# Attention values of an audio tower: float32 products in four column strips in place of a 16-bit split

## The chip, the cores and the metric

One Trainium2 chip, one of its NeuronCores. A core has a matrix engine (PE, TensorE), a vector engine (DVE, VectorE), an activation engine (ACT, ScalarE), a general one (POOL, GpSimd) and a queue for transfers (SP, SyncE), each with its own instruction stream, tied to the others by semaphores. Matrix products land in PSUM banks of 512 float32 columns by 128 partitions. The metric is device microseconds of one execution, lower is better.

## The reference, cut to what matters

Sixteen batches of 128 tokens with 256 features come out of a convolution and projection. Then one attention layer (16 heads of 16 values each) and one layer of 8 experts:

```python
h = tok(x)                                     # (16, 128, 256)
scores = einsum('bhqd,bhkd->bhqk', q, k) * scale
scores = where(causal, scores, -inf)
att = softmax(scores, axis=-1)
y = einsum('bhqk,bhkd->bhqd', att, v)          # 16 heads, 16 values each
h = h + y.transpose(0, 2, 1, 3).reshape(b, t, c) @ Wc
h = h + experts(layernorm(h))                  # top 512 tokens of each expert
```

The change touches the two lines after the softmax's exponential: the product of the exponentials with v, the division by their sum, and the layout in which the result meets Wc.

## The kernel before, in words

The program is written engine by engine, each engine's order by hand. Attention runs over the batches b = 0 to 15. `step` on PE, DVE and ACT does batch b's scores, the front (projections, rope, splits, transposes) of b + 1 and the tail (values, division, output projection) of b - 1. The step of b = 0 has no tail, that of b = 15 no front; after it comes the tail of batch 15 by itself, then the second normalisation, the router, the selection of tokens and the experts.

PE's order in a step (L553): `scores_for_max` half 0, `xhat_t`, `scores_for_max` half 1, `values` half 0, `qk`, `v`, `max_t`, `values` half 1, `scores_t` half 0 and 1, `yn_t`, `qk_t`, `out_proj`. A half is 8 heads.

Scores are made twice. The first time with queries on the partitions (L482, L484), for DVE's row maximum (L778). The maxima are split in two 16-bit parts (L786, L788), transposed by `max_t` (L491), copied by ACT (L1114), and taken off the second, transposed scores inside the product (L505). The exponentials come out with keys on the partitions.

The values are computed in float16 with the exponentials as weights. ACT computes the exponential into float16 for the first half (`exp_high`, L1119) and again into float32 `pT` (L1125); for the second half DVE casts `pT` (`high_p`, L772). POOL subtracts to get the low part (`low_p`, L345), except the very last half, where DVE does. v is split likewise (`high_v` on ACT, `low_v` on DVE, L755), with a column of ones (value 64) as 17th so that the product also gives the sum. Each head takes three matmuls of 17 moving columns (L518 to L520) into its 32 columns of `tail`, queries on the partitions. `divide` on DVE takes the reciprocal of 16 sums (L793) and multiplies (L796). `yn_t` transposes the result with two PE transposes (L527), ACT copies it (`save_ynT`), and `out_proj` (L533) multiplies with Wc into `tail`'s second half, where `add_attention` (L801) reads it.

DVE's order in a step (L809): `row_max` 0, `high_p`, `low_xT`, `row_max` 1, `split_max`, `rope` (L734 to L740), `divide`, `split_qk` (L746 to L751), `low_v`, `norm1`, `stats`, `save_qkT` (L764, L766), `add_attention`. `qk_t` on PE (L470) waits for the last split of `split_qk`, and `save_qkT` for `qk_t`. The next step's scores wait for `save_qkT`. ACT's order: `high_xT`, `save_qk` (L1088), `save_mT`, `high_v`, `high_q`, `exp_high`, `exp` 0, `save_ynT`, `save_kT`, `exp` 1.

Of the kernel before, what the change touches and what calls it, by code (L numbers as in the profile page):

```python
# [21 lines left out]
F32 = mybir.dt.float32  # L22
F16 = mybir.dt.float16
# [31 lines left out]
LIFT = 7.0  # L55
# [4 lines left out]
def at(base, n):  # L60

    return max(base + n, 0) if isinstance(base, int) else base + n if n else base


def build(nc, a, out, table):
    with ExitStack() as ctx:  # L66
        def sb(name, shape, dt=F32):
            return ctx.enter_context(nc.sbuf_tensor(name, shape, dt))

        def sem(name):  # L70
            return ctx.enter_context(nc.semaphore(name))
# [59 lines left out]
        vv = [sb(f"vv{i}", [P, 2, H, DH + 1], F16) for i in range(2)]  # L131
# [39 lines left out]
        hot_lo = [ph[:, i] for i in range(2)]  # L171
# [64 lines left out]
        v_hi = sem("v_hi")  # L236
        v_lo = sem("v_lo")
# [17 lines left out]
        ynT_ready = sem("ynT_ready")  # L255
        ynT_saved = sem("ynT_saved")
# [50 lines left out]
        p_hi = [sem("p_hi_lo"), sem("p_hi_hi")]  # L307
        p_lo = [sem("p_lo_lo"), sem("p_lo_hi")]
# [30 lines left out]

        def low_p(e, b, half):  # L340

            e.wait_ge(p_hi[half], at(b, 1))
            e.wait_ge(exp_done[half], at(b, 1))
            h = slice(8 * half, 8 * half + 8)
            e.tensor_tensor(ph[:, 1, h, :], pT[:, h, :], ph[:, 0, h, :], ALU.subtract).then_inc(p_lo[half], 1)  # L345
# [58 lines left out]
        def _(pe):  # L404
# [54 lines left out]
            def v(b):  # L459
                pe.wait_ge(v_lo, b)  # L460
                project(v_ps[:, 0:C], b, slice(2 * C, 3 * C)).then_inc(v_ready, 1)
# [61 lines left out]
            def yn_t(b):  # L523
                pe.wait_ge(yn_ready, at(b, 1))
                ynf = flat(yn[:, :, :])
                for k in range(CT):
                    x = tr(tail[:, k * P:(k + 1) * P], ynf[:, k * P:(k + 1) * P], ident[:, :])  # L527
                x.then_inc(ynT_ready, 1)

            def out_proj(b):  # L530
                pe.wait_ge(ynT_saved, at(b, 1))
                for k in range(CT):
                    x = mm(tail[:, C:2 * C], ynT[:, k, :], wc[:, k, :], start=k == 0, stop=k == CT - 1)  # L533
                x.then_inc(attn_ready, 1)
# [18 lines left out]
            def step(b, p, has_front=True, has_tail=True):  # L553
                n, o = at(b, 1), at(b, -1)
                scores_for_max(b, p, 0)
                if has_front:
                    xhat_t(n)
                scores_for_max(b, p, 1)
                if has_tail:
                    values(o, 1 - p, 0)  # L560
                if has_front:
                    qk(n)
                if has_front:
                    v(n)
# [5 lines left out]
                if has_tail:  # L570
                    yn_t(o)
                if has_front:
                    qk_t(n)
                if has_tail:
                    out_proj(o)
# [15 lines left out]
            yn_t(NB - 1)  # L591
# [99 lines left out]
        def _(ve):  # L691
# [61 lines left out]
            def low_v(b, p):  # L753
                ve.wait_ge(v_hi, at(b, 1))
                tt(vv[p][:, 1, :, 0:DH], v_ps[:, 0:C].rearrange("p (h d) -> p h d", d=DH), vv[p][:, 0, :, 0:DH],  # L755
                   ALU.subtract).then_inc(v_lo, 1)

# [9 lines left out]

            def high_p(b):

                ve.wait_ge(exp_done[1], at(b, 1))  # L770
                ve.wait_ge(pv_done[1], b)
                cp(ph[:, 0, H // 2:, :], pT[:, H // 2:, :]).then_inc(p_hi[1], 1)  # L772
# [17 lines left out]
            def divide(b):  # L790
                ve.wait_ge(pv_done[1], at(b, 1))
                y = tail[:, :].rearrange("q (h d) -> q h d", h=H)
                ve.reciprocal(rden[:, :], y[:, :, DH]).then_inc(s_rden, 1)  # L793
                ve.wait_ge(s_rden, at(b, 1))
                ve.wait_ge(ynT_ready, b)
                tt(yn[:, :, :], y[:, :, 0:DH], rden[:, :].unsqueeze(2).to_broadcast([P, H, DH]),  # L796
                   ALU.mult).then_inc(yn_ready, 1)

            def add_attention(b):
                ve.wait_ge(attn_ready, at(b, 1))  # L800
                tt(feat(b), tail[:, C:2 * C], feat(b), ALU.add).then_inc(h2_ready, 1)  # L801
# [7 lines left out]
            def step(b, p, has_front=True, has_tail=True, has_next=True, has_stats=True):  # L809
                n, o = at(b, 1), at(b, -1)  # L810
                row_max(b, 0)
                if has_tail:
                    high_p(o)
                if has_front:
                    low_xT(n)
                row_max(b, 1)
                split_max(b)
                if has_front:
                    rope(n)
                if has_tail:  # L820
                    divide(o)
                if has_front:
                    split_qk(n)
                    low_v(n, 1 - p)
# [40 lines left out]
            ve.wait_ge(zeroed, 2)  # L865
            rope(0)
            split_qk(0)
            low_v(0, 0)
# [25 lines left out]
            high_p(NB - 1)  # L894
            low_p(ve, NB - 1, 1)
# [179 lines left out]
        def _(sc):  # L1075
# [40 lines left out]
            def exp_high(b):  # L1116
                sc.wait_ge(T_ready[0], at(b, 1))
                sc.wait_ge(pv_done[0], b)
                sc.activation(flat(ph[:, 0, 0:H // 2, :]), ring[0][:, :], ACT.Exp,  # L1119
                              bias=lift[:, :]).then_inc(p_hi[0], 1)  # L1120
# [7 lines left out]
            def save_ynT(b):  # L1128
                sc.wait_ge(ynT_ready, at(b, 1))
                sc.wait_ge(attn_ready, b)  # L1130
                copy(flat(ynT[:, :, :]), tail[:, 0:C]).then_inc(ynT_saved, 1)
# [21 lines left out]
            def step(b, p, has_front=True, has_tail=True):  # L1153
# [6 lines left out]
                if has_front:  # L1160
                    high_v(n, 1 - p)
                    high_q(n)
                exp_high(b)
                exp(b, 0)
                if has_tail:
                    save_ynT(o)
# [18 lines left out]
            sc.wait_ge(zeroed, 2)  # L1185
            save_qk(0)
            high_v(0, 0)
# [10 lines left out]
            save_ynT(NB - 1)  # L1198
# [42 lines left out]
        def _(gp):  # L1241
# [23 lines left out]
            for i in range(2):  # L1265
                gp.memset(vv[i][:, :, :, :], 0.0)
            gp.memset(flat(parts[:, :, :]).bitcast(F32), 0.0)
# [4 lines left out]
            gp.memset(lift[:, :], LIFT)  # L1272
            gp.memset(ones_bf[:, :], 1.0).then_inc(zeroed, 1)
            gp.wait_ge(zeroed, 1)
            for i in range(2):
                x = gp.memset(vv[i][:, 0, :, DH], VSCALE)
            x.then_inc(zeroed, 1)
# [100 lines left out]
```

## Time and profile before

| what | value |
|---|---|
| times of three runs | 512.79, 512.39, 515.2 us (median 512.79) |
| span of the profiled execution | 511.0 us, 10737 instructions |
| PE busy | 401.2 us, 79% |
| DVE busy | 366.2 us, 72% |
| ACT busy | 243.1 us, 48% |
| POOL busy | 210.1 us, 41% |
| attention loop | about 54 to 242 us |

The profile is of one execution. Its time as a whole is the span plus a little around it; the median of the runs is 1.8 us above the span. The busy time of an engine is a sum over the whole program; which engine sets the end differs from stage to stage and is read from the timeline.

### The profile page before, as it was taken

To read this page: it belongs to the slowest core of one execution; us is meant where nothing else is said; L and a number is where in the kernel's file an instruction comes from. 1 tells how busy PE (TensorE), PEld (TensorE's weight loads), DVE (VectorE), ACT (ScalarE), POOL (GpSimd) and SP (SyncE) were. 2 spreads that over 40 slices of the span, in tenths; PEclk is the share of its full clock that TensorE was granted. 3 is DMA by queue.
4 is the path that set the end of the run, shared out by engine and by line. 5 is a ranking of instruction groups with operands and counts; after the bars stand their busy time and mean duration, and the time that the engine had idled before them with its cause. 6 is when DMAs were issued, how large, how long until landed. Compare 5 with 4: busy or idle time off the path is not lost. (4 is left out here: it accounts for less than half of the span.)

```text
span 511.0 us, 10737 instructions
## 1 busy us (share of the span) xinstructions
PE 401.2 (79%) x3946; PEld 282.8 (55%) x3946; DVE 366.2 (72%) x803; ACT 243.1 (48%) x395; POOL 210.1 (41%) x160
## 2 busy tenths in 40 slices
PE   1294889999999999977723303999999999998993
PEld 1262666667776666765522201575666758484763
DVE  0194789998989999987888884486867777675641
ACT  1182366555666555543330000849484665849450
POOL 3006043343334344331890044064838374653613
PEclk9999799999999999986655555999999999999997
DMA  4565000000000000000005006035537281726303
GB/s 135 186 203 165 2 1 12 22 10 10 10 10 10 20 11 10 12 12 12 11 1 170 1 21 218 12 84 165 140 110 196 57 243 22 227 41 208 39 4 42
DMA packets 27966, 36.61 MB, mean 72 GB/s; under 512 B 3443, under 2 KB 24564, under 8 KB 27764
## 3 DMA queue, kind: packets, MB, share of 16 engines
q1 hardware_dynamic: 21794, 27.71, 16.7%
q0 software_dynamic: 6144, 8.52, 9.2%
q8 instruction: 18, 0.29, 0.2%
q14 instruction: 10, 0.08, 0.0%
HBM read 27.77 MB, written 8.45 MB: 71 GB/s over the span
## 5 line engine op out<-in xcount | busy, mean ns | idle before, releaser
L345 POOL TENSOR_TENSOR ph<-pT,ph 128x1024 f16<-128x1024 f32 x31 | 65.9, 2126 | 119.6 <-ACT pT L1125 89.1
L1255 POOL DMA_INDIRECT out<-parts,token_of x32 | 71.1, 2223 | 83.2 <-DVE parts L1047 81.1
L647 PE MATMUL ring<-kT,wh 128*128 128x512 f16 x384 | 87.1, 386 | 1.4 <-DVE kT L1031 1.4
L1213 ACT ACTIVATE xwin<-ring,b1e 128x512 f16<-128x512 f32 x64 | 44.0, 687 | 59.3 <-PE ring L647 57.9
L1036 DVE TENSOR_TENSOR xwin<-pT,xwin 128x512 f16<-128x512 f32 x64 | 43.9, 691 | 38.1 <-ACT pT L1218 38.1
L647 PEld LDWEIGHTS ring<-kT,wh 128*128 128x128 f16 x384 | 37.5, 99 | 45.5 <-issue 2.6
L1248 POOL DMA_INDIRECT got<-token_rows,token_of x32 | 35.7, 1115 | 45.9 <-issue 45.3
L1218 ACT ACTIVATE pT<-ring,b1e 128x512 f32<-128x512 f32 x64 | 43.5, 679 | 0.0
L666 PE MATMUL ring<-wh,xwin 128*128 128x256 f16 x384 | 43.2, 273 | 0.0
L778 DVE TENSOR_REDUCE negmax<-ring 128x8 f32<-128x1024 f32 x32 | 39.1, 1221 | 1.4 <-PE ring L484 1.4
L666 PEld LDWEIGHTS ring<-wh,xwin 128*128 128x128 f16 x384 | 37.5, 98 | 4.4
L840 DVE SCALAR_TENSOR_TENSOR wh<-stage,wh 128x1024 f16<-128x1024 f32 x32 | 38.7, 1217 | 0.7
L1125 ACT ACTIVATE pT<-ring,lift 128x1024 f32<-128x1024 f32 x32 | 35.3, 1103 | 0.0
L1077 ACT ACTIVATE kT<-v_ps 128x512 f16<-128x512 f32 x8 | 4.8, 597 | 56.6 <-PE v_ps L635 56.6
L1145 ACT ACTIVATE wh<-stage 128x1024 f16<-128x1024 f32 x32 | 31.2, 1058 | 0.0
L611 PE MATMUL front<-reach,ones_bf 128*128 128x56 bf16 x160 | 10.9, 228 | 22.4 <-DVE reach L948 22.4
L482 PE MATMUL ring<-kT,qT 128*128 128x256 f16 x128 | 25.3, 280 | 2.4 <-DVE qT L766 2.1
L502 PE MATMUL ring<-qT,kT 128*128 128x128 f16 x256 | 25.7, 225 | 0.4 <-ACT mT L1077 0.4
L505 PE MATMUL ring<-mT,pick 128*128 128x128 bf16 x256 | 25.8, 225 | 0.0
L507 PE MATMUL ring<-mask_kq,ident_bf 128*128 128x512 bf16 x64 | 25.3, 396 | 0.0
L1088 ACT ACTIVATE qk<-qk_ps 128x256 f32<-128x256 f32 x16 | 6.1, 383 | 40.3 <-PE qk_ps L450 40.3
L484 PE MATMUL ring<-mask_qk,ident_bf 128*128 128x512 bf16 x64 | 25.1, 392 | 0.0
(202 smaller groups left out, 939.8 us busy)
## 6 DMA issues: line engine op xcount, KB each, us to landing
stage<-in_w SPq DMA_DIRECT2D x16, 1024.0 KB, 6.6
stage<-in_wdT SPq DMA_DIRECT2D x3, 1024.0 KB, 21.4
token_rows<-rows SPq DMA_DIRECT2D x1, 2112.0 KB, 7.9
out<-resid SPq DMA_DIRECT2D x16, 128.0 KB, 1.7
b<-in_b SPq DMA_DIRECT2D x1, 1024.0 KB, 5.3
xwin<-in_xwin SPq DMA_DIRECT2D x1, 736.0 KB
got<-token_rows,token_of POOLq DMA_INDIRECT x32, 3.7
out<-parts,token_of POOLq DMA_INDIRECT x32, 4.6
```

The source lines that it names most:

```text
L345: e.tensor_tensor(ph[:, 1, h, :], pT[:, h, :], ph[:, 0, h, :], ALU.subtract).then_inc(p_lo[half], 1)
L647: x = mm(o, W1[p][i][:, k, f * P:(f + 1) * P], gT[j][:, k, :], start=n == 0, stop=n == len(split_terms) - 1)
L666: x = mm(o, hid[i][:, f, t * P:(t + 1) * P], W2[p][j][:, f, :], start=n == 0, stop=n == len(terms) - 1)
L778: ve.tensor_reduce(negmax[:, 8 * half:8 * half + 8], ring[half][:, :].rearrange("q (h k) -> q h k", h=8), AX.X, ALU.max, negate=True).then ...
L840: x = ve.scalar_tensor_tensor(lo, src, WSCALE, hi, ALU.mult, ALU.subtract)
L1036: tt(hid[1][:, f, :], relu[:, f % 4, :], hid[0][:, f, :], ALU.subtract).then_inc(hid_lo, 1)
L1125: sc.activation(flat(pT[:, 8 * half:8 * half + 8, :]), ring[half][:, :], ACT.Exp, bias=lift[:, :]).then_inc(exp_done[half], 1)
L1145: sc.activation(hi, src, ACT.Copy, scale=WSCALE).then_inc(wsplit_hi, 1)
L1213: sc.activation(hid[0][:, f, :], h1, ACT.Relu, bias=bias, scale=1.0 / WSCALE).then_inc(hid_hi, 1)
L1218: sc.activation(relu[:, f % 4, :], h1, ACT.Relu, bias=bias, scale=1.0 / WSCALE).then_inc(relu_done, 1)
L1248: gp.indirect_dma_start(got[p][:, t, :], None, table, bass.IndirectOffsetOnAxis(ap=token_of[:, e, t:t + 1], axis=0)).then_inc(got_in, 16)
L1255: gp.indirect_dma_start(out_rows, bass.IndirectOffsetOnAxis(ap=token_of[:, e, t:t + 1], axis=0), contrib[:, t, :], None, compute_op=ALU.ad ...
```

## The change

The exponentials and v stay in float32. The roles swap: v (with zeros around it) is the weight, 32 columns for a pair of heads, and the exponentials of one head are the 128 moving columns. Heads 2i and 2i + 1 of a pair i go to the same 32 output partitions: the even head's weight is its 16 values and 16 zeros, the odd one's 16 zeros and 16 values, and the two accumulate. The four pairs of a half go to four strips of 32 array columns, at output partitions 0, 32, 64 and 96. The same is done with a weight of ones (64 and zeros), so that `tail` columns 256 to 511 hold each value's sum, repeated for 16 partitions. The result is features by queries, which is the layout that `out_proj` wants.

So a half has 16 float32 matmuls instead of 24 float16 ones; `divide` takes the reciprocal of 256 columns instead of 16 and writes `ynT` directly; `yn_t`, `save_ynT`, `exp_high`, `high_p`, `low_p`, `low_v` and the constant added in the exponential are gone; `high_v` is now `save_v` into float32; POOL has no work in the loop. `out_proj` writes into the unused half of `v_ps`. The tile that the experts use for one-hot lists is now a separate one, `hot`, and the v tiles lie in it.

```diff
-        vv = [sb(f"vv{i}", [P, 2, H, DH + 1], F16) for i in range(2)]
+        ones_v = sb("ones_v", [P, 4, DH])
-        ph = sb("ph", [P, 2, H, P], F16)
-        lift = sb("lift", [P, 1])
-        rden = sb("rden", [P, H])
-        yn = sb("yn", [P, H, DH])
+        hot = sb("hot", [P, 2, NB, P], F16)
+        vv = [hot[:, i, 0:NB // 2].rearrange("p b q -> p (b q)").bitcast(F32).rearrange("p (i j d) -> p i j d", j=4, d=DH)
+              for i in range(2)]
+        rden = sb("rden", [P, CT, P])
...
             def values(b, p, half):
-                pe.wait_ge(p_lo[half], at(b, 1))
-                pe.wait_ge(v_lo, at(b, 1))
+                pe.wait_ge(exp_done[half], at(b, 1))
+                pe.wait_ge(v_saved, at(b, 1))
+                if not half:
+                    pe.wait_ge(yn_ready, b)
+                for odd in range(2):
+                    for ones in range(2):
+                        o = tail[:, ones * C + half * P:ones * C + (half + 1) * P]
+                        for i in range(4):
+                            w = ones_v[:, 2 * odd:2 * odd + 2, :] if ones else vv[p][:, 4 * half + i, 2 * odd:2 * odd + 2, :]
+                            x = mm(o[32 * i:32 * i + 32, :], w.rearrange("p j d -> p (j d)"),
+                                   pT[:, 8 * half + 2 * i + odd, :], start=not odd and not ones, stop=odd == 1,
+                                   skip_group_check=True)
+                x.then_inc(pv_done[half], 1)
+
+            def out_proj(b):
+                pe.wait_ge(yn_ready, at(b, 1))
                 pe.wait_ge(h2_ready, b)
-                for h in range(8 * half, 8 * half + 8):
-                    o = tail[:, 32 * h:32 * h + DH + 1]
-                    mm(o, ph[:, 0, h, :], vv[p][:, 0, h, :], start=True, stop=False)
-                    mm(o, ph[:, 0, h, :], vv[p][:, 1, h, :], start=False, stop=False)
-                    x = mm(o, ph[:, 1, h, :], vv[p][:, 0, h, :], start=False, stop=True)
-                x.then_inc(pv_done[half], 1)
...
-                    x = mm(tail[:, C:2 * C], ynT[:, k, :], wc[:, k, :], start=k == 0, stop=k == CT - 1)
+                    x = mm(v_ps[:, C:2 * C], ynT[:, k, :], wc[:, k, :], start=k == 0, stop=k == CT - 1)
...
             def divide(b):
+                ve.wait_ge(pv_done[0], at(b, 1))
                 ve.wait_ge(pv_done[1], at(b, 1))
-                y = tail[:, :].rearrange("q (h d) -> q h d", h=H)
-                ve.reciprocal(rden[:, :], y[:, :, DH]).then_inc(s_rden, 1)
+                ve.reciprocal(flat(rden[:, :, :]), tail[:, C:2 * C]).then_inc(s_rden, 1)
                 ve.wait_ge(s_rden, at(b, 1))
-                ve.wait_ge(ynT_ready, b)
-                tt(yn[:, :, :], y[:, :, 0:DH], rden[:, :].unsqueeze(2).to_broadcast([P, H, DH]),
-                   ALU.mult).then_inc(yn_ready, 1)
+                ve.wait_ge(attn_ready, b)
+                tt(flat(ynT[:, :, :]), tail[:, 0:C], flat(rden[:, :, :]), ALU.mult).then_inc(yn_ready, 1)
...
-            def high_v(b, p):
+            def save_v(b, p):
                 sc.wait_ge(v_ready, at(b, 1))
                 sc.wait_ge(pv_done[1], at(b, -1))
-                copy(vv[p][:, 0, :, 0:DH], v_ps[:, 0:C].rearrange("p (h d) -> p h d", d=DH)).then_inc(v_hi, 1)
+                copy(vv[p][:, :, 0::3, :], v_ps[:, 0:C].rearrange("p (i j d) -> p i j d", j=2, d=DH)).then_inc(v_saved, 1)
...
             def exp(b, half):
                 sc.wait_ge(T_ready[half], at(b, 1))
-                sc.wait_ge(p_lo[half], b)
-                sc.activation(flat(pT[:, 8 * half:8 * half + 8, :]), ring[half][:, :], ACT.Exp,
-                              bias=lift[:, :]).then_inc(exp_done[half], 1)
+                sc.wait_ge(pv_done[half], b)
+                sc.activation(flat(pT[:, 8 * half:8 * half + 8, :]), ring[half][:, :],
+                              ACT.Exp).then_inc(exp_done[half], 1)
...
-            with gp.Fori(0, NB - 1) as b:
-                low_p(gp, b, 0)
-                low_p(gp, b, 1)
-            low_p(gp, NB - 1, 0)
```

## Rows read from the trace of the kernel before

**Rows 1.** The page's first part: busy us (share of the span) and instructions of each engine.

```profile
PE 401.2 (79%) x3946; PEld 282.8 (55%) x3946; DVE 366.2 (72%) x803; ACT 243.1 (48%) x395; POOL 210.1 (41%) x160
```

**Rows 2.** Busy by stretch: us, engines busy (x instructions), PE's granted clock, DMA share, GB/s.

```profile
118.00:130.00 12.00, 11.41 (x149) 8.54 (x147) 10.86 (x29) 7.34 (x13) 4.25 (x2) 1.00 0.03 11
...
225.00:240.00 15.00, 10.50 (x121) 8.26 (x122) 12.05 (x45) 4.17 (x6) 2.84 (x2) 0.62 0.03 10
```

**Rows 3.** DVE's timeline in one step: start us, us, engine, line, out<-in [idle before].

```profile
121.94 1.23 DVE L778 TENSOR_REDUCE negmax<-ring 128x8 f32<-128x1024 f32 x1
...
125.31 0.68 DVE L786 CAST mst<-negmax 128x16 bf16<-128x16 f32 x1
...
126.12 0.42 DVE L734 TENSOR_TENSOR rot<-qk_ps,cos_t 128x256 f32<-128x256 f32 x1
...
127.38 0.25 DVE L793 RECIPROCAL rden<-tail 128x16 f32<-128x16 f32 x1
127.67 0.42 DVE L796 TENSOR_TENSOR yn<-tail,rden 128x256 f32<-128x256 f32 x1
...
128.67 0.42 DVE L751 TENSOR_TENSOR parts<-qk,parts 128x256 f16<-128x256 f32 x1
...
133.02 1.23 DVE L778 TENSOR_REDUCE negmax<-ring 128x8 f32<-128x1024 f32 x1
```

**Rows 4.** PE's timeline in the same step.

```profile
123.01 0.17 PE L518 MATMUL tail<-vv,ph 128*128 128x17 f16 x1
...
123.62 1.46 PE L450 MATMUL qk_ps<-wqkv,xT 128*128 128x512 f16 x6
...
124.91 0.82 PE L450 MATMUL v_ps<-wqkv,xT 128*128 128x256 f16 x6
...
126.26 0.23 PE L491 MATMUL front<-ident_bf,mst 128*128 128x128 bf16 x1 [0.53 <-DVE mst L788]
...
126.97 0.38 PE L502 MATMUL ring<-qT,kT 128*128 128x128 f16 x4
...
129.83 0.61 PE L470 MATMUL front<-ident_h,parts 128*128 128x128 f16 x8
```

**Rows 5.** POOL and ACT in the same step.

```profile
123.84 2.12 POOL L345 TENSOR_TENSOR ph<-pT,ph 128x1024 f16<-128x1024 f32 x1 [2.05 <-DVE ph L772]
...
125.11 0.38 ACT L1088 ACTIVATE qk<-qk_ps 128x256 f32<-128x256 f32 x1 [2.48 <-PE qk_ps L450]
```

**Rows 6.** Groups by form (busy us, mean ns), and three lines' durations (ns min/median/max).

```profile
L450 PE MATMUL v_ps<-wqkv,xT 128*128 128x256 f16 x96 | 13.1, 273 | 0.0
...
L788 DVE TENSOR_TENSOR mst<-negmax,mst 128x16 bf16<-128x16 f32 x16 | 2.8, 175 | 0.6
...
L533 PE MATMUL tail<-wc,ynT x64: 378/380/636, 75.5 to 241.4; 128*128 128x256 f32 x64
L793 DVE RECIPROCAL rden<-tail x16: 250/251/258, 72.0 to 237.8; 128x16 f32<-128x16 f32 x16
L786 DVE CAST mst<-negmax x16: 175/679/1005, 59.6 to 224.7; 128x16 bf16<-128x16 f32 x16
```

**Rows 7.** Timeline of the last step and the tail of batch 15, PE and DVE.

```profile
221.69 1.23 DVE L778 TENSOR_REDUCE negmax<-ring 128x8 f32<-128x1024 f32 x1
...
226.01 0.29 PE L491 MATMUL front<-ident_bf,mst 128*128 128x128 bf16 x1 [2.65 <-DVE mst L788]
...
226.78 0.59 PE L502 MATMUL ring<-qT,kT 128*128 128x128 f16 x4
...
227.26 0.42 DVE L796 TENSOR_TENSOR yn<-tail,rden 128x256 f32<-128x256 f32 x1
...
231.85 0.49 PE L527 MATMUL tail<-ident,yn 128*128 128x128 f32 x2
...
231.89 2.06 DVE L337 TENSOR_TENSOR rstd<-rstd,newton 128x14 f32<-128x14 f32 x1
...
238.39 0.73 DVE L724 TENSOR_SCALAR x<-resid,mv,rstd 128x256 f32<-128x256 f32 x2
```

More of the change, by code:

```diff
@@ L54 @@
 VSCALE = 64.0
-LIFT = 7.0
 WSCALE = 64.0
@@ L170, in build @@
         hot_hi = [sb(f"hot_hi{i}", [P, NB, ST], F16) for i in range(2)]
-        hot_lo = [ph[:, i] for i in range(2)]
+        hot_lo = [hot[:, i] for i in range(2)]
         token_of = sb("token_of", [P, E, ST], U32)
@@ L235, in build @@
         qkc_saved = sem("qkc_saved")
-        v_hi = sem("v_hi")
-        v_lo = sem("v_lo")
+        v_saved = sem("v_saved")
         s_rot1 = sem("s_rot1")
@@ L338, in inverse_roots @@
                 e.wait_ge(done, first + 4 * n + 6)
[L340 to L345, printed above, removed]
         out_rows = out.rearrange("b t c -> (b t) c")
@@ L459, in v @@
             def v(b):
-                pe.wait_ge(v_lo, b)
+                pe.wait_ge(v_saved, b)
                 project(v_ps[:, 0:C], b, slice(2 * C, 3 * C)).then_inc(v_ready, 1)
@@ L512, in values @@
             def values(b, p, half):
-                pe.wait_ge(p_lo[half], at(b, 1))
-                pe.wait_ge(v_lo, at(b, 1))
-                pe.wait_ge(h2_ready, b)
-                for h in range(8 * half, 8 * half + 8):
-                    o = tail[:, 32 * h:32 * h + DH + 1]
-                    mm(o, ph[:, 0, h, :], vv[p][:, 0, h, :], start=True, stop=False)
-                    mm(o, ph[:, 0, h, :], vv[p][:, 1, h, :], start=False, stop=False)
-                    x = mm(o, ph[:, 1, h, :], vv[p][:, 0, h, :], start=False, stop=True)
-                x.then_inc(pv_done[half], 1)
-            def yn_t(b):
-                pe.wait_ge(yn_ready, at(b, 1))
-                ynf = flat(yn[:, :, :])
-                for k in range(CT):
[L527 to L532, printed above, removed]
-                    x = mm(tail[:, C:2 * C], ynT[:, k, :], wc[:, k, :], start=k == 0, stop=k == CT - 1)
+                pe.wait_ge(exp_done[half], at(b, 1))
[13 more added lines that the diff above has]
+                pe.wait_ge(yn_ready, at(b, 1))
+                pe.wait_ge(h2_ready, b)
+                for k in range(CT):
+                    x = mm(v_ps[:, C:2 * C], ynT[:, k, :], wc[:, k, :], start=k == 0, stop=k == CT - 1)
                 x.then_inc(attn_ready, 1)
@@ L590, in _ @@
             values(NB - 1, 1, 1)
-            yn_t(NB - 1)
             x2_t(0, 0)
@@ L790, in divide @@
             def divide(b):
+                ve.wait_ge(pv_done[0], at(b, 1))
                 ve.wait_ge(pv_done[1], at(b, 1))
-                y = tail[:, :].rearrange("q (h d) -> q h d", h=H)
-                ve.reciprocal(rden[:, :], y[:, :, DH]).then_inc(s_rden, 1)
+                ve.reciprocal(flat(rden[:, :, :]), tail[:, C:2 * C]).then_inc(s_rden, 1)
                 ve.wait_ge(s_rden, at(b, 1))
-                ve.wait_ge(ynT_ready, b)
-                tt(yn[:, :, :], y[:, :, 0:DH], rden[:, :].unsqueeze(2).to_broadcast([P, H, DH]),
-                   ALU.mult).then_inc(yn_ready, 1)
+                ve.wait_ge(attn_ready, b)
+                tt(flat(ynT[:, :, :]), tail[:, 0:C], flat(rden[:, :, :]), ALU.mult).then_inc(yn_ready, 1)
             def add_attention(b):
                 ve.wait_ge(attn_ready, at(b, 1))
-                tt(feat(b), tail[:, C:2 * C], feat(b), ALU.add).then_inc(h2_ready, 1)
+                tt(feat(b), v_ps[:, C:2 * C], feat(b), ALU.add).then_inc(h2_ready, 1)
             def early_roots():
@@ L823, in step @@
                     split_qk(n)
-                    low_v(n, 1 - p)
                 if has_next:
@@ L864, in _ @@
             ve.wait_ge(ld_const, 16 * 14)
-            ve.wait_ge(zeroed, 2)
+            ve.wait_ge(zeroed, 1)
             rope(0)
             split_qk(0)
-            low_v(0, 0)
             save_qkT(0, 0)
@@ L1114, in save_mT @@
                 copy(mT[:, :], mT_ps).then_inc(mT_saved, 1)
[L1116 to L1120, printed above, removed]
             def exp(b, half):
                 sc.wait_ge(T_ready[half], at(b, 1))
-                sc.wait_ge(p_lo[half], b)
-                sc.activation(flat(pT[:, 8 * half:8 * half + 8, :]), ring[half][:, :], ACT.Exp,
-                              bias=lift[:, :]).then_inc(exp_done[half], 1)
[L1128 to L1131, printed above, removed]
+                sc.wait_ge(pv_done[half], b)
+                sc.activation(flat(pT[:, 8 * half:8 * half + 8, :]), ring[half][:, :],
+                              ACT.Exp).then_inc(exp_done[half], 1)
             def high_x2T(g, p):
@@ L1160, in step @@
                 if has_front:
-                    high_v(n, 1 - p)
+                    save_v(n, 1 - p)
                     high_q(n)
-                exp_high(b)
                 exp(b, 0)
-                if has_tail:
-                    save_ynT(o)
                 if has_front:
@@ L1184, in _ @@
             high_xT(0)
-            sc.wait_ge(zeroed, 2)
+            sc.wait_ge(zeroed, 1)
             save_qk(0)
-            high_v(0, 0)
+            save_v(0, 0)
             high_q(0)
@@ L1197, in _ @@
             step(NB - 1, 1, has_front=False)
-            save_ynT(NB - 1)
             high_x2T(0, 0)
@@ L1266, in _ @@
                 gp.memset(vv[i][:, :, :, :], 0.0)
+            gp.memset(ones_v[:, 1:3, :], 0.0)
+            gp.memset(ones_v[:, 0, :], VSCALE)
+            gp.memset(ones_v[:, 3, :], VSCALE)
             gp.memset(flat(parts[:, :, :]).bitcast(F32), 0.0)
@@ L1271, in _ @@
             gp.memset(spare_ve[:, :], 0.0)
-            gp.memset(lift[:, :], LIFT)
             gp.memset(ones_bf[:, :], 1.0).then_inc(zeroed, 1)
[L1274 to L1277, printed above, removed]
             gp.wait_ge(first_stats, 1)
```

18 lines of the change are left out of this document (removed).

## The prediction

> **What bounds the kernel now.** I read the page's busy shares first [rows 1]: PE is busy 79% of the span and DVE 72%, so neither decides over the whole of it. The change lies in the attention loop alone (about 54 to 242 us), so I read the stretches next [rows 2]: inside the loop PE is busy 11.41 and DVE 10.86 of 12 us, both nearly full, at the full granted clock; around the last step PE's clock is 0.62. Then the timeline of one step, engine by engine [rows 3, 4]. A step lasts from one first row maximum on DVE to the next, 121.94 to 133.02: 11.08 us. It happens 14 times with all its parts (b = 1 to 14).
>
> In that step, counting from 121.94: DVE does its two maxima and a split and frees the max transpose, which PE starts at 4.32 (126.26). PE then does the second half of the old values (0.61, start of the next group less start of this), the 12 score groups and the two transposes of the attention rows from 5.03 to 7.89 (2.64 and 0.22, as the two stream like two float16 matmuls 0.11 apart), and then the q/k transpose. From that start to the next maximum it is 3.19 us (transposes, copies by DVE, first scores). 4.32 + 0.71 + 2.64 + 0.22 + 3.19 = 11.08. So the loop is one closed chain DVE, PE, DVE, PE. Ahead of the max transpose PE has slack: the v product starts at 124.91, its six matmuls are 0.11 apart, so PE is free at 3.63 and waits 0.69 for DVE.
>
> **What the change removes.** Per step: DVE's cast of half the exponentials (0.68), its low part of v (0.42), ACT's extra exponential (1.11) and copy (0.38), POOL's two subtractions (2.12 each), PE's two row transposes (0.22). Of these the DVE cast and the PE transposes lie on the chain. There is a hidden one: the 16-element cast of the maxima takes 679 ns in the median but 175 at least [rows 6], and where it takes 0.68 it ends at 125.99, with POOL's subtraction, which ran from 123.84 to 125.96 [rows 3, 5]. With POOL gone it should take 0.175. DVE's way to the max transpose shrinks by 0.60 and 0.50, from 4.32 to 3.2. The removed ACT work was beside; ACT is busy 7.34 of 12 us [rows 2], and the second exponential still stands behind the kT copies. POOL's memsets at the start trade one for another: zero, under the loading. DMAs and the expert part are untouched.
>
> **What it adds on PE (call it X for each half of a batch).** Before, a half is 24 matmuls of 17 columns, 25 ns apart: 0.61. After, a half is 8 heads times (value, ones) = 16 float32 matmuls with 128 moving columns. The nearest rows are the output projection and the v product [rows 6]. In float16, 17 columns take 0.17 us and 256 take 0.273, so 0.42 ns a column over a fixed part. A float32 matmul is two records (64 for 32), and one with 256 columns takes 380 ns, 107 more than in float16: it streams its columns twice. A record with 128 columns then streams like a float16 matmul of 256, whose spacing is 0.11, and one product is 0.22. No row shows four strips at work, so I bound X. One strip after another: 16 x 0.22 = 3.5. All four strips at once: 4 rounds x 0.22 plus 0.1 for entering and leaving = 1.0. I take a value between, because the two records of a product use the same strip and come in order: the second waits for the first, and only the next strip's first record can run beside it, so a product costs 0.11: 16 x 0.11 + 0.15 = 1.9.
>
> The Trainium skill (TensorE: Matmul & The Clock Gate, Part 3: Packing small matmuls) reports three matmuls in three column strips together at 2.38 times the speed of one after another, and that matmuls start in order. No row here shows it. At that ratio an estimate of X would be 1.5 and the time about 533; with strips fully side by side it is the rival of 519 below.
>
> **What it adds on DVE (call it R).** The reciprocal grows from 16 to 256 elements. An ordinary two-operand operation takes 175 ns at 16 elements [rows 6] and 0.42 us at 256 (the multiply in [rows 3]): 1.03 ns each, 158 fixed. The reciprocal takes 251 at 16. Either the 76 more are fixed, then R = 0.42 + 0.08 = 0.50; or they are per element: (251 - 158) / 16 = 5.8 ns, then R = 0.158 + 256 x 0.0058 = 1.65. With no fixed part it would be 4.0. I take 1.65, since the cast of 16 elements and the subtraction of 16 both take 175 and only this operation stands out; a fixed part is as good an explanation by the rows alone, hence a rival.
>
> The Trainium skill (VectorE: DVE Perf Modes, First, the fixed hardware budget) says that the reciprocal runs an iterative divide with a repeat count of 8. The row agrees in kind, with 5.8 ns where an ordinary element takes 1.03. Eight ordinary elements' time each would be an estimate of R = 2.2, and a forecast near 553.
>
> **Who waits.** The divide waits for both halves of the values; queued behind it on DVE are the three splits of q and k, whose last starts the q/k transpose, then the normalisation, the statistics and the copies of kT and qT. Before, the divide followed straight on rope, at 5.44, and no wait was left. The new waits cost nothing by themselves: the first half's values wait for a divide a step earlier, the divide for an output projection that ended in the step before, the projection for an addition that ends before the maxima. ACT's v copy waits for the values as before, with the q copy behind it: 1.3 us after the values, under R + 0.7.
>
> **The sum for one step.** From rows 3 to 5, from the step's start:
> - the values' first half starts at 1.07; q/k product at 1.07 + X; PE free and max transpose 1.95 later: 3.02 + X, past DVE's 3.2 from X = 0.2 on. The slack of 0.69 and DVE's gain are used up by X.
> - scores start at 3.12 + 2X; PE alone reaches the q/k transpose at 5.76 + 2X.
> - the reciprocal can start when the second half has landed (last matmul 0.17, wake-up 0.05): 3.34 + 2X, or after rope: the q/k product's copy by ACT ends 1.90 after its first matmul, rope to reciprocal is 1.26, so 4.23 + X.
> - from the reciprocal's start: R, 0.04, then 1.42 from the multiply's start to the end of the last split, 0.08: the q/k transpose at start + R + 1.54.
> - plus 3.19.
>
> X = 1.9, R = 1.65: PE alone 9.56; through the divide 7.14 + 3.19 = 10.33, the later. Period 13.52, 2.44 more than 11.08; 14 steps: +34.2.
>
> **The end of the loop.** From the last step's first maximum (221.69) to the norm right behind the last division (238.39) it is 16.70 [rows 7]. After, from 221.69: this step has no front, so PE starts the values' first half at 0.9 and is through at 2.8; max transpose 2.9 instead of 4.32; scores at 3.0 + X = 4.9 instead of 5.09. PE no longer idles 2.65 ahead of the max transpose, behind which its granted clock was low [rows 2] and the scores took 5.07 (226.78 to 231.85); at the loop's clock they take 2.64. Then the projection (four records of 0.21 and a start, 0.97), two halves (3.8), landing 0.2: 12.5. DVE's cast and low part of the last half go; its other work there (roots, addition, statistics) takes 5.3 from the multiply of batch 14: from 227.68 to 233.95, less 1.9 by which one 14-element operation was held up behind POOL [rows 7], plus 0.85. That ends at 12.4. Then R and 0.35: 14.5, or -2.2. If the clock falls all the same it is about +6.
>
> +34.2 - 2.2 = +32.0. What follows is the same work. The profiled execution has a span of 511.0, and the median of the times is 1.8 above; I keep that difference: 511.0 + 32.0 + 1.8 = 544.8, say 545.
>
> **Rivals.**
> - *Strips run one after another* (X = 3.5). For it: no row shows two matmuls streaming at once. Divide path 10.34 + 3.19 = 13.53, period 16.72, +5.64 x 14 = +79. The end, with scores at 8.2: 8.2 + 2.64 + 0.97 + 7.0 + 0.2 + 2.0 = 21.0, +4: 596.
> - *All four strips at once* (X = 1.0), slow reciprocal. Divide path 5.34 + 3.19 = 8.53, period 11.72, +9. In the end DVE is last (its 5.3 end at 11.5): 13.5, -3.2: 519. Against it: the order of the records.
> - *The reciprocal is cheap* (0.50), X = 1.9: PE alone decides, 9.56 + 3.19 = 12.75, +23.4; the end 12.5 + 0.85, -3.3: 533.
> - *The other side: four strips at once and a cheap reciprocal.* PE decides at 7.76; period 10.95, -1.8 over 14 steps; the end 10.4 + 0.85, -5.5: 506, faster. It decides from X near 1.0 with R below 0.9. For it: DVE, POOL and ACT all lose work, and PE's transposes go.
> - *The change doesn't do what it says*: strip weight loads lie open ahead of each record, or the clock falls in the loop. X above 4, beyond 610. Against it: the projection's float32 weight loads leave its records close to their streaming time.
>
> **How the numbers follow.** Forecast 545 with 0.38 (with values of X and R around it, some 530 to 560). Serial strips 0.26; four at once with a slow reciprocal 0.15; cheap reciprocal with pairs 0.07; four at once and cheap 0.08; worse than serial 0.06. The range 515 to 606 leaves out the fast case and the worst one, 0.14. A measurement of this kernel can tell about 0.5% (2.6 us) from no change. Faster: 0.08 plus a little of the 519 case, 0.10. Same: 0.05, from between 506 and 519. Slower: 0.85.
>
> **What would show it.** In the timeline after: the length of a half of the values (1.9 is my case, 3.5 serial, 1.0 four at once); the reciprocal's mean (1.65 or 0.50); the 16-element cast at 0.175; the max transpose released by PE's own queue and not by DVE; the q/k transpose waiting for DVE's last split; a period of 13.5 us; PE's clock full around the last step. The forecast falls if the strips' overlap is another than in pairs, if R is under 0.8, or if the clock changes in the loop.

## The result and the profile after

The changed kernel takes 522.17 us (median of 4 runs, 521.58 to 522.37), the kernel before 512.99 (512.39 to 515.2) beside it. The ratio is 1.0175, with a 95% interval of 1.0152 to 1.0198: slower by 9.2 us. The profiled execution has a span of 520.6 us, 9.6 more than before.

The page's busy line of the changed kernel answers to [rows 1]:

```profile
PE 407.5 (78%) x4170; PEld 280.9 (54%) x4170; DVE 366.2 (70%) x770; ACT 219.4 (42%) x363; POOL 143.7 (28%) x129
```

POOL lost 66 us and ACT 24, PE gained 6, and DVE has the very 366.2 us that it had, with 33 instructions fewer. The stretches answer to [rows 2] (us, busy time and instructions of PE, weight loads, DVE, ACT and POOL, PE's granted clock, DMA share, GB/s):

```profile
118.00:130.00 12.00, 11.19 (x149) 7.75 (x148) 10.27 (x23) 4.95 (x9) 0.00 (x0) 1.00 0.03 11
225.00:240.00 15.00, 13.30 (x200) 9.43 (x197) 11.43 (x24) 4.84 (x9) 0.00 (x0) 1.00 0.03 11
```

PE and DVE are still nearly full in the loop. The second stretch now holds most of the loop's last full step and the first 5 us of the last step (234.78 on), so it is not the same work. The clock stays at 1.00 in the rest of the last step too, from 238 to 244 us, until PE has run out of work, where before it was 0.50 from 226 to 232.

DVE's timeline of the changed kernel, one step and then the last step with the tail of batch 15, answers to [rows 3, 7] (start us, us, engine, line, operation, out<-in; in brackets the idle time and what ended it):

```profile
127.30 1.23 DVE L749 TENSOR_REDUCE negmax<-ring 128x8 f32<-128x1024 f32 x1
...
130.07 0.17 DVE L757 CAST mst<-negmax 128x16 bf16<-128x16 f32 x1
...
131.32 0.42 DVE L716 TENSOR_TENSOR rot<-qk_ps,cos_t 128x256 f32<-128x256 f32 x1 [0.86 <-ACT qk L1052]
...
132.72 1.76 DVE L764 RECIPROCAL rden<-tail 128x256 f32<-128x256 f32 x1
...
234.78 2.36 DVE L749 TENSOR_REDUCE negmax<-ring 128x8 f32<-128x1024 f32 x2
...
239.04 1.76 DVE L764 RECIPROCAL rden<-tail 128x256 f32<-128x256 f32 x1 [1.43 <-PE tail L509]
...
245.68 0.42 DVE L771 TENSOR_TENSOR resid<-v_ps,resid 128x256 f32<-128x256 f32 x1
...
246.55 1.73 DVE L764 RECIPROCAL rden<-tail 128x256 f32<-128x256 f32 x1
...
248.66 1.37 DVE L706 TENSOR_SCALAR x<-resid,mv,rstd 128x256 f32<-128x256 f32 x4
```

The first maxima of batches 1 and 15 start at 67.73 and 234.78 us, before at 66.51 and 221.69. So a step lasts (234.78 - 67.73) / 14 = 11.93 us instead of 11.08, and the 14 steps cost 11.9 us. From the last step's first maximum to the norm it is 13.88 instead of 16.70: 2.8 less. The start is 1.2 later. That need not be the change's doing: the kernel before with work added in its last step alone (the last experiment) has its first maximum of batch 1 at 67.77. What follows the loop is 0.7 shorter. 11.9 - 2.8 + 1.2 - 0.7 = 9.6.

PE's timeline of the changed kernel answers to [rows 4], with the transposes of the step before ahead of the first "...", and the max transpose of the last step at its end:

```profile
123.06 0.38 PE L494 MATMUL ring<-mask_kq,ident_bf 128*128 128x512 bf16 x1
124.10 0.62 PE L457 MATMUL front<-ident_h,parts 128*128 128x128 f16 x8 [0.66 <-DVE parts L733]
...
128.38 0.43 PE L509 MATMUL tail<-pT,hot 128*32 128x128 f32 x8
...
129.06 0.40 PE L509 MATMUL tail<-pT,ones_v 128*32 128x128 f32 x8
129.40 1.47 PE L437 MATMUL qk_ps<-wqkv,xT 128*128 128x512 f16 x6
...
131.36 0.22 PE L478 MATMUL front<-ident_bf,mst 128*128 128x128 bf16 x1
...
237.66 0.23 PE L478 MATMUL front<-ident_bf,mst 128*128 128x128 bf16 x1 [0.90 <-DVE mst L759]
```

A half of the values is four groups of eight records (four strips, two records for a float32 product), 0.22 apart: from 128.38 to 129.40, 1.02 us. The max transpose (131.36) waits for nothing but PE's own queue; in the last step, which has no front, it waits 0.90 us for DVE (237.66). The q/k transpose (124.10) waits 0.66 us for DVE's last split; this is the new late wait of the loop.

The groups of the changed kernel answer to [rows 6] (instructions, busy us, mean ns, idle before):

```profile
L764 DVE RECIPROCAL rden<-tail 128x256 f32<-128x256 f32 x16 | 28.1, 1756 | 2.2 <-PE tail L509 1.4
...
L509 PE MATMUL tail<-pT,hot 128*32 128x128 f32 x512 | 26.5, 278 | 0.0
```

The reciprocal takes 1.76 us in the mean where it took 0.25; a record of the values with 128 float32 columns takes 278 ns.

### The profile page after: what moved, and what is told of

Its sections match the earlier page's. It is cut to its first block and busy times, and to the rows that moved or that the text cites. A ratio compares the mean times of both kernels' runs of the same rounds, so it can differ in the third digit from the quotient of the medians.

```text
span 520.6 us, 10995 instructions
## 1 busy us (share of the span) xinstructions
PE 407.5 (78%) x4170; PEld 280.9 (54%) x4170; DVE 366.2 (70%) x770; ACT 219.4 (42%) x363; POOL 143.7 (28%) x129
## 5 line engine op out<-in xcount | busy, mean ns | idle before, releaser
L1083 ACT ACTIVATE pT<-ring 128x1024 f32<-128x1024 f32 x32 | 32.6, 1019 | 8.8 <-PE ring L494 8.8
L1041 ACT ACTIVATE kT<-qk_ps 64x512 f16<-64x512 f16 x32 | 17.1, 584 | 32.8 <-PE qk_ps L457 32.8
L764 DVE RECIPROCAL rden<-tail 128x256 f32<-128x256 f32 x16 | 28.1, 1756 | 2.2 <-PE tail L509 1.4
L509 PE MATMUL tail<-pT,hot 128*32 128x128 f32 x512 | 26.5, 278 | 0.0
L509 PE MATMUL tail<-pT,ones_v 128*32 128x128 f32 x512 | 25.7, 273 | 0.0
```

Source lines behind the costliest of these rows:

```text
L509: x = mm(o[32 * i:32 * i + 32, :], w.rearrange("p j d -> p (j d)"), pT[:, 8 * half + 2 * i + odd, :], start=not odd and not ones, stop=odd ...
```

## The experiments

The ratios below are to the kernel before, timed beside them on the same chip (512.7 us for the copy, strip by strip, the division behind the splits and the split reciprocal; 513.03 for the other three).

**What the reciprocal costs.** An ordinary copy stands in its place; the kernel then leaves the inversion of the sums out, and what follows the loop works on other data.

```diff
-                ve.reciprocal(flat(rden[:, :, :]), tail[:, C:2 * C]).then_inc(s_rden, 1)
+                cp(flat(rden[:, :, :]), tail[:, C:2 * C]).then_inc(s_rden, 1)
```

> The changed kernel with its 256-column reciprocal replaced by a plain copy of the same columns (0.42 us instead of 1.76); this leaves the inversion of the sums out. Theory A (the reciprocal alone turned the change into a loss: it lies between the values and the q/k transpose, which idles 0.66 behind DVE's last split): the step is then set by PE alone, 11.1 us instead of 11.93, so 14 x 0.83 = 11.6 and about 2.5 in the last step and tail: about 508 us, below the kernel before. Theory B (the float32 products on PE are what costs, the reciprocal hides beside them): no more than 2 us gained, 520 or more.

Measured: 505.43 us (504.72 to 506.54), ratio 0.9861 (0.9835 to 0.9887). DVE's timeline:

```profile
122.33 1.23 DVE L749 TENSOR_REDUCE negmax<-ring 128x8 f32<-128x1024 f32 x1
...
127.75 0.42 DVE L764 COPY rden<-tail 128x256 f32<-128x256 f32 x1
...
133.40 1.23 DVE L749 TENSOR_REDUCE negmax<-ring 128x8 f32<-128x1024 f32 x1
```

PE's timeline of the same kernel, at the end of the scores:

```profile
129.99 0.38 PE L494 MATMUL ring<-mask_kq,ident_bf 128*128 128x512 bf16 x1
130.21 0.61 PE L457 MATMUL front<-ident_h,parts 128*128 128x128 f16 x8
```

The q/k transpose comes 0.22 behind the last score group, the ordinary spacing: DVE is no longer waited for. So the reciprocal is what makes each step longer: of the 1.34 us that it takes beyond a copy (1.76 less 0.42) 0.86 show in the step, and the rest lay in DVE's lead over PE. The step is 11.07 us (122.33 to 133.40), just what it was before the change. This is the first thing to learn from the case: even at the price of a copy, the change gives the loop nothing. PE pays 0.41 more for each half of the values (1.02 for 0.61); the first 0.41 goes into the 0.69 that PE used to idle ahead of the max transpose, the second is paid for by what is left of that idle time and by the removed row transposes (0.22). What the copy gains lies in the loop's end (221.93 to 233.13, 11.2 us for 16.70 before the change and 13.88 after it) and, some 2.4 us (503.3 - 233.13 for 511.0 - 238.39), behind the loop, where its data differ; what makes that part stays open.

**How strips share PE.** The same products, one strip after another.

```diff
-                for odd in range(2):
-                    for ones in range(2):
-                        o = tail[:, ones * C + half * P:ones * C + (half + 1) * P]
-                        for i in range(4):
+                for i in range(4):
+                    for odd in range(2):
+                        for ones in range(2):
+                            o = tail[:, ones * C + half * P:ones * C + (half + 1) * P]
```

> The changed kernel with the same 16 products of a half in another order: all four products of one strip, then the next strip. Theory A (matmuls start in order, and one waits for the strip's previous one): a half is nearly serial, 16 x 0.22 = 3.4 us less the overlap at three seams, so about 3.0 to 3.4, and by the sum of the prediction the step becomes about 16 us: 575 to 590. Theory B (the strips have queues of their own, deep enough for the 8 records of a strip; the two records of one product, always neighbours on one strip, already overlap with the other strips): a half stays at about 1.0 and the time at 522. In between, pairs: 540 to 550.

Measured: 559.44 us (559.13 to 560.24), ratio 1.0915 (1.0888 to 1.0941). PE's timeline, one half of the values:

```profile
126.09 0.41 PE L509 MATMUL tail<-pT,hot 128*32 128x128 f32 x2
126.33 0.38 PE L509 MATMUL tail<-pT,ones_v 128*32 128x128 f32 x2
126.55 0.41 PE L509 MATMUL tail<-pT,hot 128*32 128x128 f32 x4
126.77 0.41 PE L509 MATMUL tail<-pT,ones_v 128*32 128x128 f32 x4
...
127.70 0.41 PE L509 MATMUL tail<-pT,ones_v 128*32 128x128 f32 x4
127.95 0.38 PE L509 MATMUL tail<-pT,hot 128*32 128x128 f32 x2
128.17 0.38 PE L509 MATMUL tail<-pT,ones_v 128*32 128x128 f32 x2
128.48 0.82 PE L437 MATMUL qk_ps<-wqkv,xT 128*128 128x512 f16 x3
```

No theory had this number: a half lasts 2.39 us, between one strip at a time (3.5) and four (1.0). The ten slots read: two records (one product) in the first two, four (two products) in the next six, two again in the last two. A strip has four products here, by turns with `hot` (values) and `ones_v` as weight. The rows don't name strips, but at 126.55 four records with `hot` stand ahead of any with `ones_v`, where the program has only two: a later strip's product has started ahead of an earlier one's. So strip 1's first product must be the one beside strip 0's third, and its second beside strip 0's fourth. The reading that fits all ten slots is that a strip runs one product and holds one more; PE passes a held product and goes on to the next strip, and stops only at a third product for the same strip. With this X the prediction's formula gives a step of 3.34 + 2 x 2.39 + 1.76 + 1.54 + 3.19 = 14.61 us, and the trace has 14.61 (66.43 to 81.04, the first maxima of batches 1 and 2).

**Is one held product the rule?** If so, two products in a row for each strip should cost nothing.

```diff
-                    for ones in range(2):
-                        o = tail[:, ones * C + half * P:ones * C + (half + 1) * P]
-                        for i in range(4):
+                    for i in range(4):
+                        for ones in range(2):
+                            o = tail[:, ones * C + half * P:ones * C + (half + 1) * P]
```

> The changed kernel with the order of products value, ones on strip 0, then the same on strips 1, 2, 3. Theory A (each strip runs one product and holds one more, and PE goes on issuing to the other strips until a strip has a third; this fits the ten slots of 0.22 to 0.25 us that a half took strip by strip): all four strips still run together, a half stays at 1.0 us, 522. Theory B (starts in program order, a product waits for the one ahead on its strip and holds back all behind it): pairs at most, a half of about 1.6 to 1.9, 540 or more.

Measured: 522.39 us (521.97 to 522.71), ratio 1.0181 (1.0161 to 1.0201), as the changed kernel. PE's timeline, one half:

```profile
128.34 0.45 PE L509 MATMUL tail<-pT,hot 128*32 128x128 f32 x8
...
129.02 0.44 PE L509 MATMUL tail<-pT,ones_v 128*32 128x128 f32 x8
```

All four strips still run together in every slot, although each strip is given two products before the next strip gets one. A half lasts 1.05 us (128.34 to 129.39). Three in a row were not run.

**Is it DVE's queue, or where the reciprocal stands in it?** The division goes behind the splits of q and k.

```diff
-                if has_tail:
-                    divide(o)
                 if has_front:
                     split_qk(n)
+                if has_tail:
+                    divide(o)
```

> The changed kernel with the whole division moved behind the splits of q and k on DVE. The q/k transpose no longer waits for the reciprocal, but the normalisation, the statistics and the copies of kT and qT now do. Theory A (DVE's queue is the path, wherever the division stands in it ahead of those copies): the copies start at about 10.05 us of the step instead of 9.83, the step is 12.0 to 12.2: 523 to 526, no gain. Theory B (only the wait for the last split counts): the step falls to PE's own 11.1, 510.

Measured: 521.65 us (520.99 to 524.42), ratio 1.019 (1.0158 to 1.0222): no different from the changed kernel. PE's timeline:

```profile
122.16 0.61 PE L457 MATMUL front<-ident_h,parts 128*128 128x128 f16 x8
...
123.57 1.13 PE L518 MATMUL v_ps<-wc,ynT 128*128 128x256 f32 x4 [0.35 <-DVE ynT L767]
125.29 0.38 PE L469 MATMUL ring<-kT,qT 128*128 128x256 f16 x2 [0.59 <-DVE qT L743]
```

The q/k transpose is free, but the projection now waits 0.35 for the division and the scores 0.59 for the copies of q, which DVE reaches later. The step is 11.99 us (DVE's last split at 120.97 and 132.96). The same work in the same queue, in another order, is as late: it has to be taken out of the stretch in which PE waits for DVE.

**A part of the reciprocal under a wait.** In the changed kernel DVE waits 0.86 us for ACT's copy of q and k ahead of rope. Half of the sums are ready by then. So the first half's sums go to a free part of the scores' first bank (whose maxima are taken; PE waits for that), and DVE inverts those 128 columns there. `values` runs both value products first, then the ones.

```diff
+        sums = [ring[0][:, 512:512 + P], tail[:, C + P:2 * C]]
...
+            def invert(b, half):
+                ve.wait_ge(pv_done[half], at(b, 1))
+                ve.reciprocal(rden[:, half, :], sums[half]).then_inc(s_rden, 1)
...
             def divide(b):
-                ve.wait_ge(pv_done[0], at(b, 1))
-                ve.wait_ge(pv_done[1], at(b, 1))
-                ve.reciprocal(flat(rden[:, :, :]), tail[:, C:2 * C]).then_inc(s_rden, 1)
-                ve.wait_ge(s_rden, at(b, 1))
+                invert(b, 1)
+                ve.wait_ge(s_rden, at(2 * b, 2))
...
+                if has_tail:
+                    invert(o, 0)
```

> The changed kernel with the reciprocal split by halves: the first half's sums go to another PSUM bank (in the first scores' ring, free between the first maximum and the second scores), and its 128-column reciprocal stands between the split of the maxima and rope, where DVE waits 0.86 us for ACT's copy of q and k. Theory A (the reciprocal's place on DVE's path to the q/k transpose is the cost): a 128-column reciprocal takes about 0.96, so the path to the q/k transpose shrinks by about 0.7 and the step goes from 11.93 to 11.2; 14 x 0.7 = 10 and 1 in the tail: about 511, a little under the kernel before. Theory B (DVE's total work or PE sets the step): 518 to 522.

Measured: 508.05 us (6 runs, 506.54 to 509.07), ratio 0.9906 (0.9884 to 0.9928): faster than the kernel before, and 14 us faster than the change. DVE's timeline:

```profile
121.47 1.23 DVE L754 TENSOR_REDUCE negmax<-ring 128x8 f32<-128x1024 f32 x1
...
124.55 0.95 DVE L768 RECIPROCAL rden<-ring 128x128 f32<-128x128 f32 x1
125.49 0.42 DVE L721 TENSOR_TENSOR rot<-qk_ps,cos_t 128x256 f32<-128x256 f32 x1
...
126.83 0.96 DVE L768 RECIPROCAL rden<-tail 128x128 f32<-128x128 f32 x1
...
128.83 0.42 DVE L738 TENSOR_TENSOR parts<-qk,parts 128x256 f16<-128x256 f32 x1
...
132.54 1.23 DVE L754 TENSOR_REDUCE negmax<-ring 128x8 f32<-128x1024 f32 x1
```

PE's timeline of the same kernel, at the end of the scores:

```profile
129.14 0.38 PE L497 MATMUL ring<-mask_kq,ident_bf 128*128 128x512 bf16 x1
129.35 0.61 PE L458 MATMUL front<-ident_h,parts 128*128 128x128 f16 x8
```

The first reciprocal has taken the place of the wait; rope follows with no idle time, the last split ends at 129.25, and the transposes come 0.21 behind the scores. The step is 11.07 us again, the end 13.0 (221.08 to 234.10). The step of 11.07 for the expected 11.2 makes 1.8 of the 3 us by which the kernel is faster than expected.

**Does POOL hold up the 16-element cast?** A subtraction of 128x1024 on spare tiles, released by the first maxima, is given back to POOL in every step of the changed kernel.

```diff
+            with gp.Fori(0, NB) as b:
+                gp.wait_ge(row_maxed[0], at(b, 1))
+                gp.wait_ge(spared, b)
+                gp.tensor_tensor(spare_half[:, :], spare_pool[:, :], spare_half[:, :], ALU.subtract).then_inc(spared, 1)
```

> The changed kernel with one POOL subtraction of 128 x 1024 a step on tiles that nobody reads, begun with the first row maximum's end, as the kernel before had it there. Theory A (while POOL subtracts, DVE's 16-element cast of the maxima waits for it): the cast goes back from 0.17 to some 0.7 us and ends with POOL's operation; the transpose of the maxima moves from 4.06 to at most 4.1 us of the step, since PE is later there anyway: 522, no change. Theory B (the long cast had another cause, the wait for the second maximum or the transposes): it stays at 0.17.

Measured: 521.67 us (520.86 to 522.04), ratio 1.0162 (1.0142 to 1.0182). POOL's timeline:

```profile
127.73 2.13 POOL L1244 TENSOR_TENSOR got<-got 128x1024 f16<-128x1024 f32 x1 [9.77 <-DVE negmax L752]
```

DVE's timeline in the same step:

```profile
129.20 0.69 DVE L760 CAST mst<-negmax 128x16 bf16<-128x16 f32 x1
...
130.44 0.43 DVE L719 TENSOR_TENSOR rot<-qk_ps,cos_t 128x256 f32<-128x256 f32 x1 [0.34 <-ACT qk L1055]
```

The cast's durations over the whole kernel (ns: least, median, most):

```profile
L760 DVE CAST mst<-negmax x16: 175/689/1016, 59.3 to 236.3; 128x16 bf16<-128x16 f32 x16
```

The cast is slow again and ends at 129.89, POOL's operation at 129.86. The time does not move, since the wait ahead of rope shrinks from 0.86 to 0.34 in turn; PE starts the max transpose at 130.48, 4.06 into the step as without POOL's work.

**What the clock is worth in the last step.** The kernel before, with twelve extra matmuls of 512 columns in the last step, where PE idled 2.65 us.

```diff
+                if not has_front:
+                    for i in range(12):
+                        mm(v_ps[:, :], wqkv[:, 0, 0, 0:P], wqkv[:, 0, 0, 0:512], start=True, stop=True)
```

> The kernel before, with 12 matmuls of 512 columns whose result nobody reads, in the last step only, where PE idles 2.65 us ahead of the transpose of the maxima. Theory A (that idle stretch let PE's clock fall, and the changed kernel gained 2.8 us in its last step mostly because its longer values fill it): the granted clock from 225 to 232 goes from 0.62 to 1, the 12 score groups take 2.64 instead of 5.07, and the time falls by 2 to 3 us: about 510. Theory B (the gain is the removed work on DVE and ACT; the clock falls anyway or does not matter): 512.7.

Measured: 512.81 us (12 runs, 511.33 to 513.79), ratio 0.9992 (0.9979 to 1.0005). A stretch of the last step (columns as above):

```profile
226.00:232.00 6.00, 5.00 (x70) 3.49 (x68) 4.66 (x28) 2.75 (x5) 1.21 (x2) 1.00 0.01 2
```

DVE's timeline in the last step and the tail:

```profile
222.97 1.23 DVE L781 TENSOR_REDUCE negmax<-ring 128x8 f32<-128x1024 f32 x1
...
231.85 2.09 DVE L333 TENSOR_TENSOR newton<-newton,var 128x14 f32<-128x14 f32 x1
...
235.23 0.42 DVE L804 TENSOR_TENSOR resid<-tail,resid 128x256 f32<-128x256 f32 x1
...
236.10 0.66 DVE L775 CAST ph<-pT 128x1024 f16<-128x1024 f32 x1
236.80 1.23 DVE L345 TENSOR_TENSOR ph<-pT,ph 128x1024 f16<-128x1024 f32 x1
...
239.56 1.38 DVE L727 TENSOR_SCALAR x<-resid,mv,rstd 128x256 f32<-128x256 f32 x4
```

PE's timeline, the start of batch 15's values:

```profile
235.80 0.17 PE L518 MATMUL tail<-vv,ph 128*128 128x17 f16 x1 [2.70 <-DVE resid L804]
```

The clock is full and the score groups take 2.65 us (228.00 to 230.65) instead of 5.07, yet the end is as late: 222.97 to 239.56 is 16.59, before 16.70. PE's gain of 2.4 us ends in a wait of 2.70 for DVE's addition, which stands behind the roots. So for the kernel before the expected 510 did not come: there the clock was worth nothing. What a fallen clock would cost the changed kernel, which gives PE longer work in this stretch, no run shows.

## Why the prediction was right in direction and wrong in size

The chain of waits was right, but one term of it, X, was mis-sized, since the prediction had wrong how strips share PE, and with it the forecast of 545 missed by 23 us. The direction was in part luck. The prediction had two grounds for slower: X, which at 1.9 would have cost some 23 us even with a cheap reciprocal, and R. The first fell away. With the measured X the sign hangs on R alone, as the run with the copy shows (505.43, faster), and the prediction took R = 1.65 over 0.50 while it called the other as good an explanation by the rows. The terms one by one:

- **X, a half's products: this is the step that failed.** "The second waits for the first, and only the next strip's first record can run beside it, so a product costs 0.11" gave 1.9 us; it is 1.02. By the reading that fits the runs, a product does wait, but in its strip, and PE goes on to the other strips meanwhile. Four strips then run together in each 0.22 us. It was the case of "all four strips at once" with a slow reciprocal, forecast as 519 with a chance of 0.15. The objection to it, the order of the records, did not hold back the other strips. The Trainium skill (TensorE: Matmul & The Clock Gate, Part 3: Packing small matmuls) says that matmuls start in the order of the program. The strip-by-strip run does not agree: four records with `hot` stand in the slot at 126.55, ahead of the next ones with `ones_v`, and by the reading above strip 1's first product, the fifth of the program, has the slot of strip 0's third. The page's speed of 2.38 is for three strips; here four strips take one slot of 0.22 where one strip takes the same slot for one product, so 4 for four strips.
- **R, the reciprocal of 256 columns:** forecast 1.65, measured 1.76. The choice of a price by element held: 0.251, 0.95 and 1.76 us for 16, 128 and 256 columns are some 6.2 ns a column (1756 - 158 over 256), not 5.8. The Trainium skill's divide with a repeat count of 8 (VectorE: DVE Perf Modes, First, the fixed hardware budget) agrees in kind; the estimate of 2.2 drawn from it was too long.
- **The chain.** With both measured terms the sum is 3.34 + 2.04 = 5.38 to the start of the reciprocal (measured 5.42, 127.30 to 132.72), and 5.38 + 1.76 + 1.54 + 3.19 = 11.87 for the step (measured 11.93). PE alone was given 5.76 + 2.04 = 7.80 to the q/k transpose; with the copy for the reciprocal it is 7.88 (122.33 to 130.21). The wait that was forecast, for DVE's last split, is the late one, and the forecast that the freed copies and subtractions would not help the loop was right.
- **The 16-element cast** went to 0.175 in all 16 cases, as said, and in the loop it was worth nothing, as said: PE's own queue starts the max transpose at 4.06 (forecast 3.02 + X = 4.04). In the last step it counts, since PE waits there for DVE: 1.00 before, 0.18 after. That POOL is what held it was read off one row; giving POOL its operation back showed it.
- **The end:** forecast -2.2, measured -2.8. With X = 1.0 the rival's sum was 13.5, measured 13.88; of the missing 0.4 the two reciprocals make 0.2, and the rest is spread over DVE's other work. DVE is last there, as the rival had it; the forecast had PE and DVE level (12.5 and 12.4), and PE is through with its values by 244.4, 2 us ahead of the last reciprocal. The clock did stay full while PE had work. The +6 for a fallen clock was not put to the test; the return of the clock, which the forecast counted as a gain on PE, gave the kernel before nothing. What shortened the end is DVE's own path: from the first maximum to the addition 10.90 us for 12.36 (no root is held until POOL's subtraction ends any more, 1.9 us, and the cast and the short cast give 1.4; the longer values and reciprocal take 0.4 and 1.5 back), and from the addition to the norm 2.98 for 4.34 (the cast, the low part and the wait of 0.91 for the values behind it go, 2.8 together; the reciprocal grows by 1.5). Together 2.8.
- **The sum:** 14 x 0.85 - 2.8 = +9.1, against +34.2 - 2.2. The rest, 1.2 later at the start and 0.7 earlier behind the loop, was forecast as zero; its cause stays open.

So why slower? Not through PE, where the float32 strips cost what the idle time gives. DVE lost the cast and the low part of v, but those 1.10 us came back as 1.51 of reciprocal (1.76 for 0.25), and in a worse place. Of the cast's 0.68 and the short cast's 0.50, ahead of the max transpose, DVE could use nothing, since it then waits for PE and ACT; the reciprocal stands between the second half's values and the splits that start the next transposes, where it counts as soon as DVE's lead is used up. The split form shows it from the other side: nearly the same DVE work (1.9 us for 1.76), half of it moved into the wait, and the kernel is 0.9% faster than before.

## What to carry to other kernels

Short float32 products in column strips were cheap here when they were spread over all four strips: give no strip more than two products before the others have theirs (three were not run, four cost 1.4 us a half). When a change trades work of one kind for another on the engine that closes the loop, place it before adding it up: time removed ahead of a wait for another engine is lost, and time added behind it counts as far as it goes beyond the engine's lead (0.86 of 1.34 us here). And where a sum has been made transposed, its reciprocal is taken over the queries of each half, here 256 columns for 16, so ask whether part of it can run under a wait.

## What the runs showed of the hardware that was not expected

- A half took 1.02 us with the strips in turn, 1.05 with two products in a row for each strip, and 2.39 with four in a row, where records started out of the program's order. The reading that fits all three is that a column strip runs one product and holds a second, and PE goes past it to other strips.
- A float32 product of 128 moving columns with 32-column weights takes a slot of 0.22 to 0.25 us whether one, two or four strips are at work in it.
- DVE's reciprocal from PSUM costs some 6.2 ns for each column of 128 partitions, six times the 1.03 of an ordinary element.
- A cast of 16 columns from SBUF to SBUF took up to 1.0 us while POOL ran a subtraction on SBUF tiles, and ended with it. The Trainium skill (SBUF — State Buffer, Who interferes with whom) tells of copies and casts of VectorE that share a port pair with GpSimd and wait for its whole instruction; the 0.69 us cast that ends 0.03 behind POOL's operation agrees.
